# Cross-attention scores of two heads in separate row tiles of TensorE

## The edit

The score matmuls of a unit use only the rows that hold their head: 32 rows (two heads of 16 features, one of them zeroed in `KBD`) or 64 rows. The two heads of a unit are chosen so that they lie in different rows (for 16 features heads 0 and 2, 1 and 3, 4 and 6, ...), and their matmuls are issued in turns. The columns of `MC` are ordered anew, so that after the transposition the maxima of a head lie in the rows of its tile, where the fourth matmul reads them; `OF_SLOT` (at most 4 x 77 columns) replaces `OF_HEAD` (up to 16 x 77), and its constants are built once by GpSimd in the set-up. The value matmuls read the halves of the exponentials in the new order of heads.

```diff
@@ -689,8 +689,10 @@
         ones = sb("ones", [P, P])
         ones_bf = sb("ones_bf", [P, P], BF16)
         block16 = sb("block16", [P, 8])
+        block8 = sb("block8", [P, 16])
+        tile_of = sb("tile_of", [P, 8])
         block64 = sb("block64", [P, 2])
-        of_head = sb("of_head", [P, 16])
+        of_slot = {16: sb("of_slot_16", [P, 4]), 64: sb("of_slot_64", [P, 2])}
         half_power = sb("half_power", [P, 2, TILES])
         stats = sb("stats", [P, TILES, 6])
         mv = sb("mv", [P, TILES, 2])
@@ -731,7 +733,7 @@
         KBD = STACK[:, 0:4, :].rearrange("p a n -> p (a n)")[:, 0:4 * 8 * C].rearrange(
             "p (a f h k) -> p a f h k", a=2, f=FH, h=8)
         MS = STACK[:, 4, :].rearrange("p (a n) -> p a n", a=2)
-        OF_HEAD = STACK[:, 5:7, :].rearrange("p a n -> p (a n)")[:, 0:16 * C].rearrange("p (h k) -> p h k", h=16)
+        OF_SLOT = STACK[:, 5, 0:4 * C].rearrange("p (h k) -> p h k", h=4)
         DUMP = TMP[:, :].bitcast(BF16)
         PSUMS = MASK_Q[:, 0:4, :].rearrange("p t n -> p (t n)").bitcast(F32).rearrange("p (a n) -> p a n", a=2)
 
@@ -796,6 +798,15 @@
         def copy_of(s, group):
             return group % 2 if s.a.dh == 16 else 0
 
+        def heads_of(a, pair):
+            return (4 * (pair // 2) + pair % 2, 4 * (pair // 2) + pair % 2 + 2) if a.dh == 16 else (2 * pair, 2 * pair + 1)
+
+        def place_of(a, head):
+            f, hh = divmod(head, a.heads // 2)
+            if a.dh == 16:
+                return slice(hh // 2 * 32, hh // 2 * 32 + 32), f, hh, 2 * f + hh % 2
+            return slice(64 * hh, 64 * hh + 64), f, hh, f
+
         def wait_weights(engine, s):
             engine.wait_ge(weights_in[s.phase % 2], 32 * (s.phase // 2 + 1))
 
@@ -998,7 +1009,7 @@
                         then(nc.gpsimd.memset(ones[:, :], 1.0))
                         then(nc.gpsimd.memset(ones_bf[:, :], 1.0))
                         then(nc.gpsimd.memset(MC[:, :], 0.0))
-                        for tile, width in ((block16, 16), (block64, 64)):
+                        for tile, width in ((block16, 16), (block64, 64), (block8, 8)):
                             cols = P // width
                             then(nc.gpsimd.memset(tile[:, :], 1.0))
 
@@ -1006,10 +1017,15 @@
                                                          base=0, pattern=[[-width, cols]], channel_multiplier=1))
                             then(nc.gpsimd.affine_select(out=tile[:, :], in_=tile[:, :], compare_op=ALU.is_ge, fill=0.0,
                                                          base=width - 1, pattern=[[width, cols]], channel_multiplier=-1))
-                        then(nc.gpsimd.memset(of_head[:, :], 0.0))
-                        for t in range(8):
-                            then(nc.gpsimd.affine_select(out=of_head[:, :], in_=of_head[:, :], compare_op=ALU.not_equal,
-                                                         fill=1.0, base=-16 * t, pattern=[[-1, 16]], channel_multiplier=1))
+                        then(nc.gpsimd.tensor_tensor(of_slot[64][:, :], block8[:, 0:2], block8[:, 8:10], ALU.add))
+                        then(nc.gpsimd.tensor_tensor(of_slot[16][:, :], block8[:, 0:4], block8[:, 4:8], ALU.add))
+                        for i in (8, 12):
+                            then(nc.gpsimd.tensor_tensor(of_slot[16][:, :], of_slot[16][:, :], block8[:, i:i + 4],
+                                                         ALU.add))
+                        then(nc.gpsimd.memset(tile_of[:, :], 0.0))
+                        for t in range(16):
+                            then(nc.gpsimd.affine_select(out=tile_of[:, :], in_=tile_of[:, :], compare_op=ALU.not_equal,
+                                                         fill=1.0, base=-8 * t, pattern=[[-1, 8]], channel_multiplier=1))
                         pool.wait_ge(padded, 7)
                     elif s.a.number == 3:
                         for slot in range(SETS):
@@ -1031,10 +1047,10 @@
                                 KBD[:, i, f, 0:per, :], src.rearrange("p (o k) -> p o k", o=1).to_broadcast([P, per, C]),
                                 blocks[:, 0:per].rearrange("p (h o) -> p h o", o=1).to_broadcast([P, per, C]),
                                 ALU.mult))
-                    heads = s.a.heads
-                    link(nc.gpsimd.tensor_copy(OF_HEAD[:, 0:heads, :],
-                                               of_head[:, 0:heads].rearrange("p (h o) -> p h o", o=1)
-                                               .to_broadcast([P, heads, C])))
+                    slots_ = FH * per // (P // 32 if s.a.dh == 16 else 2)
+                    link(nc.gpsimd.tensor_copy(OF_SLOT[:, 0:slots_, :],
+                                               of_slot[s.a.dh][:, :].rearrange("p (h o) -> p h o", o=1)
+                                               .to_broadcast([P, slots_, C])))
                     nc.gpsimd.drain().then_inc(keys_spread, 1)
             nc.gpsimd.drain().then_inc(ended, 1)
 
@@ -1241,21 +1257,17 @@
                         if s.pair == 0:
                             pe.wait_ge(hi_written, s.kq)
                             pe.wait_ge(dve_emptied, s.dve)
-                        per = s.a.heads // 2
-                        for i in range(2):
-                            head = 2 * s.pair + i
-                            f, hh = divmod(head, per)
-                            half = slice(s.half * HALF, (s.half + 1) * HALF)
-                            dst = PS[0:C, bank + i, :]
-                            k_hi, k_lo = KBD[:, 0, f, hh, :], KBD[:, 1, f, hh, :]
-                            q_hi, q_lo = QK[:, 0, f, half], QK[:, 1, f, half]
-                            nc.tensor.matmul(dst, k_hi, q_hi, start=True, stop=False)
-                            nc.tensor.matmul(dst, k_lo, q_hi, start=False, stop=False)
-                            nc.tensor.matmul(dst, k_hi, q_lo, start=False, stop=False)
+                        queries = slice(s.half * HALF, (s.half + 1) * HALF)
+                        for of_k, of_q in ((0, 0), (1, 0), (0, 1)):
+                            for i in range(2):
+                                rows_, f, hh, _ = place_of(s.a, heads_of(s.a, s.pair)[i])
+                                nc.tensor.matmul(PS[0:C, bank + i, :], KBD[rows_, of_k, f, hh, :],
+                                                 QK[rows_, of_q, f, queries], start=of_k + of_q == 0, stop=False)
                         pe.wait_ge(m_spread, s.ms)
                         for i in range(2):
-                            last = nc.tensor.matmul(PS[0:C, bank + i, :], OF_HEAD[:, 2 * s.pair + i, :],
-                                                    MS[:, s.half, :], start=False, stop=True)
+                            rows_, _, _, slot = place_of(s.a, heads_of(s.a, s.pair)[i])
+                            last = nc.tensor.matmul(PS[0:C, bank + i, :], OF_SLOT[rows_, slot, :],
+                                                    MS[rows_, s.half, :], start=False, stop=True)
                     last.then_inc(km_filled, 1)
                 elif k == "km_rest":
 
@@ -1301,7 +1313,7 @@
                             last = nc.tensor.matmul(
                                 PS[32 * i:32 * i + 32, ACC, :],
                                 V16[0:C, 0, 4 * s.g + i, :],
-                                bufs[i // 2][0:C, i % 2 * HALF:(i % 2 + 1) * HALF], start=True, stop=True)
+                                bufs[i % 2][0:C, i // 2 * HALF:(i // 2 + 1) * HALF], start=True, stop=True)
                     else:
                         for i in range(2):
                             head = 2 * s.g + i
@@ -1613,14 +1625,13 @@
                                                        ALU.add, ALU.max, to).then_inc(qm_reduced, 1)
                     else:
                         if s.a.dh == 16:
-                            per = 4
-                            to = MC[:, 16 * s.tile + 8 * s.f + 4 * s.half:16 * s.tile + 8 * s.f + 4 * s.half + 4]
+                            to = MC[:, :].rearrange("p (r f b t) -> p r f b t", f=2, b=2, t=8)
+                            to = to[:, 2 * s.half:2 * s.half + 2, s.f, :, s.tile]
+                            scores = PS[:, s.bank, 0:4 * C].rearrange("p (r b k) -> p r b k", b=2, k=C)
                         else:
-                            per = 2
-                            to = MC[:, 16 * s.tile + 2 * s.f:16 * s.tile + 2 * s.f + 2]
-                        nc.vector.tensor_reduce(
-                            to, PS[:, s.bank, 0:per * C].rearrange("p (h k) -> p h k", k=C),
-                            AX.X, ALU.max).then_inc(qm_reduced, 1)
+                            to = MC[:, :].rearrange("p (r g) -> p r g", r=2)[:, :, 8 * s.f + s.tile]
+                            scores = PS[:, s.bank, 0:2 * C].rearrange("p (h k) -> p h k", k=C)
+                        nc.vector.tensor_reduce(to, scores, AX.X, ALU.max).then_inc(qm_reduced, 1)
                 elif k == "join":
 
```

(2 more changed lines are left out.)

## The computation

```python
scores = einsum('bhqd,bhkd->bhqk', Q, K) * scale
out = einsum('bhqk,bhkd->bhqd', softmax(scores), V)
```

## The kernel as it stood

| what | value |
|---|---|
| time, median of 3 runs (lowest to highest) | 905.4 us (903.96 to 907.44) |
| profiled execution: its time / span of the slowest core | 906.52 / 904.8 us |
| PE, DVE, ACT, POOL busy, share of the span | 86%, 55%, 38%, 15% |
| share of the chain that ended last: PE, DVE, ACT | 70%, 14%, 4% |
| attention 1, second half, 362 to 386 us: PE, ACT, DVE busy, granted clock | 21.65, 10.94, 3.41 us, 0.98 |
| attentions 5 and 6, 812 to 842 and 858 to 892 us: PE busy, granted clock | 26.55 and 30.03 us, 0.95 and 0.85 |
| exponential of a unit (ACT, L1431), mean | 1.023 us |
| maximum of four heads (DVE, L1621), mean | 0.440 us |
| eight value matmuls, four transposes of two units (PE, L1301, L1347), in the chain | 1.00 and 0.44 us |
| set-up of constants on POOL, end; its wait for ACT before 42.50 us | 23.78; 13.91 us |

### Its profile

One profiled execution on the slowest core, in us unless ns is written; L12 is line 12 of the kernel. 1 busy time (PEld: TensorE's weight loads), 2 busy tenths in 40 slices (PEclk: granted clock), 3 DMA queues, 4 the chain that ended last, 5 costly groups with the idle time before them and its releaser, 6 DMA issues.

```text
span 904.8 us, 10870 instructions; the slowest of 8 cores (894.9 to 904.8 us)
## 1 busy us (share of the span) xinstructions
PE 775.6 (86%) x3605; PEld 395.1 (44%) x3607; DVE 499.8 (55%) x1353; ACT 348.2 (38%) x446; POOL 136.4 (15%) x113
## 2 busy tenths in 40 slices
PE   4989999999999779889988779899957689579694
PEld 2443333433332535454864445444434443334442
DVE  7697777777730452140133788777387564741354
ACT  2335565565666224424221343244524225114222
POOL 5310000000000310001000231233432223310300
PEclk9869999999999899979996899899969889869877
DMA  9640332233000030001010018130002800010000
GB/s 269 98 75 1 54 46 26 37 53 55 1 1 1 1 117 0 1 15 55 1 71 1 0 71 183 28 70 1 1 1 90 189 1 1 0 59 0 1 0 24
DMA packets 15215, 38.40 MB, mean 42 GB/s; under 512 B 3099, under 2 KB 6968, under 8 KB 14264
## 3 DMA queue, kind: packets, MB, share of 16 engines
q1 hardware_dynamic: 15160, 37.70, 19.1%
HBM read 16.63 MB, written 0.52 MB: 19 GB/s over the span
## 4 chain that ended last, share of the span: by engine, by line
PE 70%; DVE 14%; issue 6%; ACT 4%; DMA 3%; SPq 2%; POOL 1%; DVEq 0%; ACTq 0%; POOLq 0%
PE PS L1290 7%; PE PS L1162 7%; PE PS L1105 7%; PE PS L1238 6%; PE PS L1296 5%; PE PS L1223 5%; PE PS L1267 4%; PE PS L1126 3%; PE PS L1227 3%; PE PS L1136 3%; PE PS L1252 2%; DVE MC L1621 2%; PE PS L1347 2%; PE PS L1120 2%; PE PS L1090 2%
## 5 line engine op out<-in xcount | busy, mean ns | idle before, releaser
L1431 ACT ACTIVATE VP<-PS 128x1024 f32<-128x1024 f32 (+1 forms) x160 | 162.9, 1023 | 170.5 <-PE PS L1267 103.0
L1612 DVE CUSTOM_DVE_ANT_0 TMP<-PS,MASK_Q 128x512 bf16<-128x512 f32 x256 | 162.2, 687 | 47.7 <-PE PS L1162 47.7
L1162 PE MATMUL PS<-STACK 48*128 48x512 f32 (+1 forms) x352 | 140.0, 556 | 14.1 <-DMA STACK<-QK 10.0
L1431 ACT ACTIVATE VP<-PS,kneg 128x1024 f32<-128x1024 f32 x48 | 53.4, 1114 | 72.5 <-PE PS L1238 61.6
L1162 PEld LDWEIGHTS PS<-STACK 48*128 48x128 f32 (+1 forms) x352 | 59.9, 206 | 48.6 <-DVE M L1612 32.1
L1612 DVE CUSTOM_DVE_ANT_0 TMP<-PS,KEY_ROW 128x512 bf16<-128x512 f32 x96 | 61.8, 688 | 31.1 <-PE PS L1162 30.9
L1290 PE MATMUL PS<-VP 128*32 128x512 f32 x512 | 68.2, 605 | 0.2 <-ACT VP L1431 0.2
L1267 PE MATMUL PS<-MASK_K,ident_bf 64*128 64x512 bf16 x256 | 66.2, 391 | 1.9
L1223 PE MATMUL PS<-STACK 49*128 49x512 f32 x256 | 66.4, 514 | 0.6 <-DMA STACK<-MT 0.5
L1680 DVE RECIPROCAL REC<-PS 128x16 f32<-128x16 f32 x24 | 6.2, 258 | 106.2 <-PE PS L1347 106.2
L1030 POOL TENSOR_TENSOR STACK<-QK,block 128x616 fp32r<-128x616 f32 (+1 forms) x16 | 16.5, 1034 | 306.3 <-DVE QK L1576 283.8
(11 more groups left out here) (164 smaller groups left out, 1170.3 us busy)
## 6 DMA issues: line engine op xcount, KB each, us to landing
STACK<-QK SPq DMA_DIRECT2D x12, 512.0 KB, 6.9
STACK<-QK SPq DMA_DIRECT2D x36, 128.0 KB, 3.9
STACK<-QK SPq DMA_DIRECT2D x64, 64.0 KB, 3.2
STACK<-QK SPq DMA_DIRECT2D x16, 256.0 KB, 6.3
W_even<-weights SPq DMA_DIRECT2D x3, 1024.0 KB, 4.9
W_odd<-weights SPq DMA_DIRECT2D x3, 1024.0 KB, 5.3
R_even<-rows SPq DMA_DIRECT2D x4, 512.0 KB, 8.3
R_odd<-rows SPq DMA_DIRECT2D x4, 512.0 KB, 5.9
```

Of the source, the lines that this page charges most:

```text
L1162: last = nc.tensor.matmul(PS[:, s.bank, :], qq, kk[:, s.half * HALF:(s.half + 1) * HALF], start=True, stop=True)
L1431: nc.scalar.activation(PR[0:rows_, s.buf, :], PS[0:rows_, bank:bank + 2, :].rearrange("p a n -> p (a n)"), ACT.Exp, bias=bias, scale=s.a.s ...
L1612: nc.vector.tensor_tensor_reduce(DUMP[:, dump], PS[:, s.bank, :], lowered, 1.0, -3e38, ALU.add, ALU.max, to).then_inc(qm_reduced, 1)
```

## Measured

Run time went up by 3.0%.

| | before | after |
|---|---|---|
| time, median of 10 runs (lowest to highest), us | 905.81 (903.96 to 910.46) | 934.23 (928.06 to 937.11) |
| ratio to before, 95% interval | | 1.0303 (1.0277 to 1.0328) |
| span of the profiled execution's slowest core, us | 904.8 | 934.6 |
| granted clock over the span, lowest to highest of 8 cores | 0.910 to 0.927 | 0.833 to 0.853 |

The change made the kernel 3.0% slower. In some executions, also of the kernel before, the cores of one die show a lower granted clock and the time is some per cent longer; every ratio here leaves those out. The units of attention 1 first, on the slowest core: the windows view over them, before and after (from the first score matmul to the last value matmul; us, busy time of PE, PEld, DVE, ACT, POOL, then PEclk, DMA share, GB/s). PEld is TensorE's loading of weights.

What follows compares the result with a forecast made beforehand. The prediction took TensorE's queue to set the pace: 905.4 us, less 30 (16-feature heads) and 3 (attention 2), plus 3 where VectorE maxima or late exponentials take over, gives 875 us, range 865 to 889.

Steps and rivals of the forecast that it cites:

- A pair of matmuls of two heads in different rows costs what one matmul costs.: Score matmuls of the cross-attentions: a pair in different rows was to cost 0.23 us, as in the self-attention.
- So a unit falls from 1.91 to 0.95 us, 30 us in 32 units.: Score matmuls of the 16-feature heads: each pair of heads was to take about 0.95 us, saving 30 us over 32.
- The size at full clock: The forecast saving on 16-feature heads: about 0.95 us of score matmuls per pair of heads, 30 us in all.
- Attention 2 gains 3 us.: Four units of attention 2, at a clock of 0.72 and partly waiting for VectorE: an estimated saving of 3 us.
- The extra set-up on GpSimd falls into a wait.: Set-up on GpSimd: about 4 us of extra work was to fit into its 13.9 us wait.
- The slower end: the low clock in the cross-attentions, about 925 us.: Cross-attentions: an emptier TensorE gets the low clock, pairs take about 0.45 us; about 925 us; slower given 0.04.

## Looking back

### Why the prediction was wrong

The main cause: with 32-row tiles TensorE lost its full clock in the cross-attentions with 16-feature heads (1, 5 and 6). In attention 1 the granted clock was 0.50 in place of 1.00 (1.2 in place of 2.4 GHz), its units went from 46.8 us to between 58 and 59 us, and the kernel from 905.8 to 934.2 us. With the three score products put back on all 128 rows and all else as changed, the clock there was 1.00, the units took 47.0 us, and the kernel 1.003 times the time of the kernel before. With tiles of 64 rows, and the same number and order of matmuls as changed, the clock there was 1.00 too (one core that entered it at 0.50 was at 1.00 some 4 us later), the units took 35 to 37 us, and the kernel 892.5 us, which is 0.983 (0.979 to 0.987) of the time of the kernel before, run beside it.

- *A pair of matmuls of two heads in different rows costs what one matmul costs.* Right. In the first unit on a core that entered attention 1 at full clock, three pairs took 0.73 us, 0.24 each.
- *So a unit falls from 1.91 to 0.95 us, 30 us in 32 units.* This step failed. It took over the speed of the self-attention, whose matmuls of 48 to 64 rows ran at full clock, for tiles of 32 rows, and the sum has no term for a change of the clock. At 0.50 a pair takes 0.45 us, the last one 0.55, a unit 1.91 us as before: nothing was gained on the scores. All that stands beside them was lost at half clock: the value matmuls of two units went from 1.00 to 1.87 us, the four transposes from 0.44 to 1.05 us, and two units from 5.30 to 6.74 us.
- *The size at full clock* was too large as well. With 64-row tiles a unit took 1.10 us, not 0.95: three pairs took 0.76 us, and the last one, before matmuls of another tile form, held the engine for 0.34 us, not 0.23. The units of attentions 1, 5 and 6 together became 24 us shorter, not 30.
- *Attention 2 gains 3 us.* Wrong. Its heads have 64 features, so its tiles have 64 rows in the changed kernel, and its units took 27.1 to 32.0 us (clock 0.50 to 0.62) against 23.4 to 27.4 (0.77 to 0.93). With the three products back on 128 rows and all else as changed they took 22.1 to 27.5 us (0.77 to 1.00), so the loss goes with the products in tiles. But it need not be the tile: in the kernel before with the two products of low parts left out, four matmuls over all 128 rows a unit, they took 23.4 to 30.7 us (0.52 to 0.79), so lighter units alone went with the lower clock too. The two were not separated.
- *The extra set-up on GpSimd falls into a wait.* Only in part. GpSimd's wait on the slowest core shrank (11.85 us in place of 13.91), but its addition to X, which follows the set-up, began at 27.8 to 29.7 us in place of 23.0 to 24.7. There it overlapped VectorE's conversion of the mask, which took 7.4 to 8.8 us in place of 4.5 on every core (lines of the slowest core, before and after, below), and the first score matmul of self-attention 0 began at 40.6 to 42.7 us (before 38.0 to 40.9). So some 2 us came through at that place. With the products back on 128 rows and the set-up kept the kernel took 1.003 times the time before, which leaves room for them; no run has the set-up alone.

```profile
29.53 4.49 DVE L1480 TENSOR_SCALAR MASK_Q<-VP 128x4096 bf16<-128x4096 uint8 x2
28.16 8.64 DVE L1492 TENSOR_SCALAR MASK_Q<-VP 128x4096 bf16<-128x4096 uint8 x2
```

- *The slower end: the low clock in the cross-attentions, about 925 us.* This is what happened, in effect (934.2 us), and it was given a chance of a few per cent. Its reason, a TensorE emptier in time, is not what the runs show in attention 1: the kernel with half of the score matmuls, on 128 rows, was the emptier one (30.21 us busy of 33.00) and kept 1.00, while the changed kernel was busy 58.96 of 59.30 us at 0.50. The Trainium skill, "TensorE: Matmul & The Clock Gate", section "HAM oscillation — how this bites in real kernels", puts such falls down to long gaps between matmuls. Beside the fall stand gaps of 1.0 us ahead of the first unit and 0.3 us behind its scores; the kernel with 64-row tiles has the same gaps there, and on seven of its cores all units ran at 1.00. With 32-row tiles the clock then stayed at 0.50 for 55 us with hardly a gap (23.97 of 24.00 us busy from 362 to 386 us). Gaps do not explain that; the measurement decides.

Three things stay open: whether it is the tile of 32 rows or the 64 of 128 rows in use at a time that goes with the low clock, whether in attention 2 it is the tiles or the lighter units, and why two cores of the kernel with 64-row tiles ran its unchanged self-attention 0 some 15 us longer, at a clock of 0.82.

### What to carry to other kernels

A saving of matmul time is worth what the clock leaves of it: before halving the work of a stage by smaller tiles, ask whether the trace has matmuls of just that tile size at the full clock. Here 64-row tiles had such a witness, the self-attention, and 32-row tiles had none. Nor does a witness in one stage settle another: 64-row tiles ran at 1.00 in attention 1 and at 0.50 to 0.79 in attention 2 of the same kernel. A busy TensorE is no proof of a fast one; read the granted clock of the stage beside its busy time, and include in the sum the other matmuls of the stage, since they slow down with it.

### What the hardware did unexpectedly

Two heads on 32 + 32 rows ran at 0.50 with TensorE busy 58.96 of 59.30 us; on 64 + 64 rows, 48 of them zero for each head, the same work ran at 1.00. Neither order of full-row products cost more: their starts lay 0.23 us apart when issued in turns into two banks, as when one head's came in a row. The pair of matmuls ahead of a change of tile form held the engine for 0.34 to 0.39 us, a pair followed by one of the same form for 0.23. VectorE's conversion of the mask took 8.64 us beside a GpSimd addition, and 4.49 us without it.
